# One row of maxima, a residual on GpSimd, 64-wide softmax sums, a later table load and a new order in a four-layer kernel

## What was changed

- The maxima go into a tile of their own (nm1, 128 rows of zeros but for rows 96 to 111), written once; each score block is a second matmul with it, accumulated onto the first. Rows 96 to 111 of qM are written no more by this copy.
- The first layer's residual moves from VectorE to GpSimd; the gate is multiplied into the values once.
- The sums of the second softmax are 64 wide: the two batches go to different rows. `l_sums` has 32 matmuls instead of 16, `l_recips` 8 of 64 columns instead of 4 of 128 in each half.
- `halves` (480 KB) and most of `late` become `later`, issued behind the head weights of all four groups; `late` (343 KB) keeps 322 of its columns (165 KB).
- One GpSimd operation fewer in e_comb. Every engine's order is new.

```diff
-LATE = dict(before=64, gb=EXPERTS, gbias=EXPERTS,
-            b1=EB, gwT=2 * EXPERTS, bo=D, b2=D, lowrow=1, rest=2, idb=P // 2)
-HALVES = dict(sel1=4 * P, selr=PAIRS1 * P, sel3=P, cnt=PAIRS1 * 32)
+LATE = dict(bo=D, rest=2, idb=P // 2)
+LATER = dict(sel1=2 * P, selr=PAIRS1 * P, sel3=P // 2, cnt=PAIRS1 * 32,
+             before=64, gb=EXPERTS, gbias=EXPERTS, b1=EB, gwT=2 * EXPERTS, b2=D, lowrow=1)
...
-                (head_query, (6, 14, 17, 19)),
-                (head_out, (12, 16, 18, 21)),
-                (rope_in, (15,)),
-                (late_in, (13,)),
-                (halves_in, (20,)),
+                (head_query, (8, 14, 17, 18)),
+                (head_out, (12, 16, 19, 20)),
+                (rope_in, (13,)),
+                (late_in, (15,)),
+                (later_in, (21,)),
...
+                g.tensor_scalar(rowgate[:, :], rowhalf, gT[:, 0:1], None, ALU.mult).then_inc(a_vz, 1)
...
+            def a_residual(t, p):
+                g.wait_ge(a_att, 2 * t + 2)
+                g.tensor_tensor(xs[:, t, :], xs[:, t, :], att1[:, p].rearrange("p h i -> p (h i)"), ALU.add).then_inc(a_x, 1)
...
-                a.activation(qM[96:112, p].rearrange("p b h g n -> p (b h) (g n)"),
-                             bank[3][0:16, 0:2 * P].unsqueeze(1).broadcast_to([16, 4, 2 * P]),
-                             ACT.Copy, scale=-1.0 / (S_Q * S_K)).then_inc(a_nm, 1)
+                a.activation(nm1[96:112, p], bank[3][0:16, 0:2 * P], ACT.Copy, scale=-1.0 / (S_Q * S_K)).then_inc(a_nm, 1)
...
-                        last = pe.matmul(bank[4 + j % 2][:, c * D:(c + 1) * D], kM[:, p, b, j % 2, 2 * c:2 * c + 2, :].rearrange("p k n -> p (k n)"),
-                                         qM[:, p, b, j % 2].rearrange("p g n -> p (g n)"), start=True, stop=True)
+                        pe.matmul(into, kept, qM[:, p, b, j % 2].rearrange("p g n -> p (g n)"), start=True, stop=False)
+                        last = pe.matmul(into, kept, nm1[:, p], start=False, stop=True)
...
-                for n, (r, pp, k) in enumerate((r, pp, k) for r in range(2) for pp in range(2) for k in range(4)):
-                    last = pe.matmul(bank[3][32 * k:32 * k + 32, P:2 * P], cnt[:, 4 * r + k, :],
-                                     PT3[:, p, pp, r, k * P:(k + 1) * P], start=(n < 4), stop=(n >= 12))
+                for n, (b, r, pp, k) in enumerate((b, r, pp, k) for b in range(2) for r in range(2) for pp in range(2) for k in range(4)):
+                    last = pe.matmul(bank[3][32 * k:32 * k + 32, P:P + SEQ], cnt[:, b, 4 * r + k, :],
+                                     PT3[:, p, pp, r, k * P + 64 * b:k * P + 64 * b + 64], start=(n < 4), stop=(n >= 28))
...
-                    for k in range(4):
-                        last = pe.matmul(bank[0][:, k * P:(k + 1) * P], selr[:, 4 * c + k, :], rr3[:, p],
+                    for k in range(PAIRS1):
+                        last = pe.matmul(bank[0][:, 64 * k:64 * k + 64], selr[:, c, k, :], rr3[:, p],
                                          start=True, stop=True)
...
-                v.scalar_tensor_tensor(xs[:, t, :], att1[:, p].rearrange("p h i -> p (h i)"), gT[:, 0:1], xs[:, t, :],
-                                       ALU.mult, ALU.add).then_inc(a_x, 1)
...
-                        v.reciprocal(rs3[:, p], bank[3][:, P:2 * P]).then_inc(l_rc, 1)
+                        v.reciprocal(rs3[:, p], bank[3][:, P:P + SEQ]).then_inc(l_rc, 1)
```

More of the change, by code:

```diff
@@ L106, in build @@
         cosT, sinT, cosN, sinN = (tables[:, tables_at[n]] for n in ("cosT", "sinT", "cosN", "sinN"))
[L107 to L110, removed]
-        idb = late[:, late_at["idb"]].bitcast(BF16)
[L112 to L116, removed]
+        before = later[:, later_at["before"]].rearrange("p (a b) -> p a b", a=8)
+        gb, gbias, b1c = (later[:, later_at[n]] for n in ("gb", "gbias", "b1"))
+        bo, rest = (late[:, late_at[n]] for n in ("bo", "rest"))
+        gwT = later[:, later_at["gwT"]].rearrange("p (c e) -> p c e", c=2)
+        b2f = later[0:3 * GATES, later_at["b2"]]
+        idb = late[:, late_at["idb"]].bitcast(BF16)
+        sel1 = later[:, later_at["sel1"]].bitcast(BF16).rearrange("p (a b) -> p a b", a=4)
+        selr = later[:, later_at["selr"]].bitcast(F16).rearrange("p (b a n) -> p b a n", b=2, a=PAIRS1)
+        sel3 = later[:, later_at["sel3"]].bitcast(BF16)
+        lowrow = later[:, later_at["lowrow"]]
+        cnt = later[:, later_at["cnt"]].bitcast(F16).rearrange("p (s a n) -> p s a n", s=2, a=PAIRS1)
         gT = sb("gT", [P, 4])
+        rowgate = sb("rowgate", [P, 2])
         g3s = sb("g3s", [P, 2])
@@ L258, in build @@
         mx1 = m1.take([2, 2, 16])
+        nm1 = m1.take([2, 2 * P], F16)
         PT1 = m1.take([2, 4, 512])
@@ L299, in build @@
         PT3 = m3.take([2, 2, 2, 512], F16)
-        rs3 = m3.take([2, P])
-        rh3 = m3.take([2, P], F16)
-        rr3 = m3.take([2, P], F16)
+        rs3 = m3.take([2, SEQ])
+        rh3 = m3.take([2, SEQ], F16)
+        rr3 = m3.take([2, SEQ], F16)
         rb3 = m3.take([2, 512])
@@ L358, in build @@
         comb = m4.take([2, 8])
-        cres = m4.take([2, 2, 8])
+        cres = m4.take([2, 8])
         cT16 = m4.take([2, P], BF16)
@@ L731, in _ @@
[L731 to L736, removed]
+                (rstd(g, ln1), (1, 3, 5, 12)),
+                (normalise(g, ln1, a_qh), (2, 4, 7, 14)),
+                (a_qnlow, (6, 10, 16)),
+                (zero_values, (8,)),
+                (a_values, (9, 15, 24, 28)),
@@ new lines, in _ @@
+                (a_residual, (18, 22, 30, 36)),
+                (a_keys_late, (11, 17)),
+                (bias_scale, (19,)),
+                (bias_parts, (23, 27, 31)),
+                (router_weights, (51,)),
+                (rstd(g, ln2), (20, 26, 32, 39)),
+                (normalise(g, ln2, f_tr), (21, 29, 35, 43)),
+                (f_rparts, (25, 33, 38, 45)),
+                (b2_scale, (59,)),
+                (f_xbias, (34, 47, 52, 58)),
+                (zero_blocks, (13, 42)),
@@ new lines, in _ @@
+                (f_round, (40, 44, 50, 55)),
+                (l_keys, (41, 37, 46)),
+                (rstd(g, ln3), (48, 53, 57, 62)),
+                (l_values, (54, 49, 56)),
+                (b2_parts, (60, 61, 64)),
+                (l_plow(0), (63, 66, 70, 75)),
+                (l_plow(1), (65, 67, 71, 76)),
+                (l_clow(0), (68, 73, 78, 82)),
+                (l_clow(1), (69, 74, 79, 83)),
+                (rstd(g, ln4), (72, 77, 81, 86)),
+                (e_comb, (80, 84, 90, 93)),
@@ L738, in _ @@
+                (e_low(0), (85, 89, 94, 97)),
+                (e_low(1), (87, 91, 95, 98)),
+                (e_low(2), (88, 92, 96, 99)))
         @block.scalar
@@ L996, in _ @@
[L996 to L1001, removed]
+                (gates, (2,)),
+                (absolute_sum, (8, 15, 22)),
+                (a_nmax, (4, 10, 20, 30)),
+                (a_exps(0), (6, 12, 23, 34)),
+                (a_exps(1), (7, 13, 24, 35)),
@@ new lines, in _ @@
+                (a_exps(2), (9, 17, 26, 37)),
+                (a_exps(3), (11, 18, 27, 38)),
+                (a_oevac, (14, 21, 31, 41)),
+                (u_out, (16, 33, 47, 60)),
+                (v_out, (19, 36, 50, 63)),
+                (ternary_out, (28, 32, 46)),
+                (wa_high, (25, 40, 52, 67)),
+                (wb_high, (29, 43, 55, 71)),
+                (f_xevac, (39, 45, 51, 59)),
+                (f_silu(0), (42, 48, 54, 62)),
+                (f_silu(1), (44, 49, 57, 66)),
@@ L1002, in _ @@
+                (f_hevac, (53, 56, 68, 74)),
+                (l_keys_high, (58, 64)),
+                (normalise(a, ln3, l_tr), (61, 70, 76, 84)),
+                (l_tevac, (65, 72, 79, 87)),
+                (l_qevac(0), (69, 77, 83, 91)),
+                (l_qevac(1), (73, 81, 88, 98)),
+                (l_nmax, (78, 86, 94, 104)),
+                (l_values_high, (75, 85)),
+                (l_exps(0), (80, 90, 100, 108)),
+                (l_exps(1), (82, 93, 101, 109)),
                 (w1_high, (89, 99)),
-                (l_revac(0), (92, 102, 112, 116)),
@@ L1012, in _ @@
[L1012 to L1017 removed]
+                (l_chigh(1), (97, 107, 117, 126)),
+                (w2_high, (113, 127)),
+                (normalise(a, ln4, e_tr), (106, 115, 125, 139)),
+                (e_tevac, (110, 121, 130, 141)),
@@ L1019, in _ @@
+                (e_tanh, (120, 131, 144, 149)),
+                (e_silu(0), (118, 129, 136, 146)),
+                (e_silu(1), (122, 132, 140, 154)),
+                (e_ctev, (128, 137, 148, 152)),
+                (e_silu(2), (123, 134, 145, 155)),
+                (e_high(0), (133, 142, 150, 156)),
+                (e_high(1), (135, 143, 151, 157)),
+                (e_high(2), (138, 147, 153, 158)))
         @block.tensor
@@ new lines, in _ @@
+                (a_trans, (6, 20, 34, 50)),
+                (a_pass1(0), (12, 27, 38, 56)),
+                (a_pass1(1), (14, 28, 42, 59)),
```

(123 more changed lines are left out.)

254 lines of the change are left out of this document (52 added, 202 removed).

## The computation

```python
# first attention: scores = qh @ kh / sqrt(8); softmax; @ vh
# second attention
q_big   = einsum('bshk,hkq->bshq', (x @ Wq.T), w_kc_q)
kv_rope = kv_c * cos + rotate_half(kv_c) * sin
scores  = einsum('bhsr,bhlr->bhsl', q_big @ W_qr, kv_rope @ W_kr)
ctx_c   = einsum('bhsl,bld->bhsd', softmax(scores), kv_rope)
out     = einsum('bhsd,hkd->bshk', ctx_c, w_kc_kv).reshape(b, s, H * K) @ Wo.T
# four layers
x = x + tanh(g_xattn[0]) * attn0(layernorm(x), ctx)
x = x + tanh(g_ffn[0])   * bitlinear_ffn(layernorm(x))
x = x + tanh(g_xattn[1]) * attn1(layernorm(x), ctx)
x = x + tanh(g_ffn[1])   * experts(layernorm(x))
```

## Where the time went without the edit

| | before |
|---|---|
| time, median of 3 | 143.19 us |
| profiled execution | 143.28 us, span 141.5 us on its slowest core |
| spans of the eight cores | 140.3 to 141.5 us |
| PE / DVE / ACT / POOL busy | 126.7 / 117.8 / 108.7 / 94.4 us |
| TensorE clock granted | 1.0 |
| moved | 17.29 MB |

### Its profile

One profiled execution on the slowest core, in us unless ns is written; L12 is line 12 of the kernel. 1 busy time (PEld: TensorE's weight loads), 2 busy tenths in 40 slices (PEclk: granted clock), 3 DMA queues, 4 the chain that ended last, 5 costly groups with the idle time before them and its releaser, 6 DMA issues.

```text
span 141.5 us, 4774 instructions; the slowest of 8 cores (140.3 to 141.5 us)
## 1 busy us (share of the span) xinstructions
PE 126.7 (90%) x1854; PEld 96.4 (68%) x1858; DVE 117.8 (83%) x281; ACT 108.7 (77%) x210; POOL 94.4 (67%) x166
## 2 busy tenths in 40 slices
PE   0897799968989799899999899989999999999992
PEld 0354445543654566677988788857899989999981
DVE  6677978999988999989989899969998989885521
ACT  3122999999989986688769899979798985946820
POOL 3565383899376778799663737588448569588750
PEclk9999999999999999999999999999999999999999
DMA  3799999999999950000082920000000000010111
GB/s 112 155 208 299 362 332 321 251 241 359 233 266 220 288 212 8 5 0 7 0 306 107 325 87 5 0 5 0 5 2 5 2 5 0 0 44 0 42 37 37
DMA packets 4342, 17.29 MB, mean 122 GB/s; under 512 B 520, under 2 KB 1928, under 8 KB 3168
## 3 DMA queue, kind: packets, MB, share of 16 engines
q1 hardware_dynamic: 4320, 16.99, 40.8%
HBM read 16.46 MB, written 0.52 MB: 120 GB/s over the span
## 4 chain that ended last, share of the span: by engine, by line
PE 61%; DMA 21%; SPq 7%; ACT 4%; issue 3%; POOL 2%; DVE 1%; DVEq 0%
DMA arena<-in_WCO 21%; PE bank L1447 11%; PE bank L1481 10%; PE bank L1390 8%; PE bank L1273 5%; PE bank L1212 5%; PE bank L1238 3%; PE bank L1378 2%; PE bank L1070 2%; PE bank L1322 2%; POOL arena L703 2%; PE bank L1051 2%; SPq L431 2%; PE bank L1358 1%; PE bank L1080 1%
## 5 line engine op out<-in xcount | busy, mean ns | idle before, releaser
L1447 PE MATMUL bank<-arena,w1T 128*128 128x128 f16 x264 | 16.3, 219 | 0.1
L1447 PEld LDWEIGHTS bank<-arena,w1T 128*128 128x128 f16 x264 | 15.2, 98 | 0.3 <-issue 0.2
L1481 PE MATMUL bank<-w2T,arena 128*128 128x256 f16 x132 | 15.2, 272 | 0.0
L687 POOL TENSOR_TENSOR arena<-arena 128x512 f16<-128x512 f32 (+1 forms) x12 | 13.1, 1104 | 2.9 <-ACT arena L970 2.8
L212 POOL TENSOR_TENSOR arena<-arena,half 128x1 f32<-128x1 f32 x16 | 9.1, 571 | 8.9 <-DVE arena L201 8.8
L703 POOL TENSOR_TENSOR arena<-arena 128x512 f16<-128x512 f32 x8 | 9.4, 1187 | 7.5 <-ACT arena L904 7.3
L958 ACT ACTIVATE arena<-bank,late 128x128 f32<-128x128 f32 x44 | 12.7, 374 | 1.9 <-DVE arena L1867 1.5
L1481 PEld LDWEIGHTS bank<-w2T,arena 128*128 128x128 f16 x132 | 12.8, 98 | 1.4
L1649 DVE TENSOR_REDUCE arena<-bank 128x8 f32<-128x512 f32 x16 | 10.6, 684 | 2.2 <-PE bank L1117 2.2
L1273 PE MATMUL bank<-arena,wA 128*128 128x128 f16 x192 | 12.2, 219 | 0.0
L1273 PEld LDWEIGHTS bank<-arena,wA 128*128 128x128 f16 x192 | 11.3, 98 | 0.5
(11 more groups left out here) (216 smaller groups left out, 364.9 us busy)
## 6 DMA issues: line engine op xcount, KB each, us to landing
arena<-in_WCO SPq DMA_DIRECT2D x3, 1152.0 KB, 20.4
arena<-in_w SPq DMA_DIRECT2D x3, 1024.0 KB, 13.2
arena<-in_DC SPq DMA_DIRECT2D x3, 576.0 KB, 20.7
arena<-in_w1T SPq DMA_DIRECT2D x1, 1408.0 KB, 6.8
arena<-in_w2T SPq DMA_DIRECT2D x1, 1408.0 KB, 7.1
w2T<-in_WCO SPq DMA_DIRECT2D x1, 1152.0 KB, 31.0
rope<-in_rope SPq DMA_DIRECT2D x1, 640.0 KB, 24.9
w1T<-in_DC SPq DMA_DIRECT2D x1, 576.0 KB, 26.3
```

What stands on the lines that cost most here:

```text
L687: g.tensor_tensor(hs[:, p, 1, part], hf[:, p, part], hs[:, p, 0, part], ALU.subtract).then_inc(e_hs, 1)
L1447: last = pe.matmul(bank[HID4[(p + c) % 2]][:, (j - j0) * P:(j - j0 + 1) * P], w1T[:, wp, k, j * P:(j + 1) * P], xT4[:, p, xp, k, :], start ...
L1481: last = pe.matmul(bank[OUT4[t]][:, 0:D], hs[:, p, hp, j * P:(j + 1) * P], w2T[:, wp, j, :], start=False, stop=(j == EB - 1 and n == 2))
```

## Forecast, written ahead of the run

It took TensorE to bound the kernel after the last weights arrive at 40.4 us, with waits on loads and other engines before. Terms: 0.6 + 0.7 + 0.3 - 0.8 = 0.8 us faster, 142.4 us, range 140.8 to 144.0.

## On the chip

The edit cost 2.2% of the run time.

The changed kernel takes 146.39 us (median of 4 runs, 145.66 to 147.08) against 143.26 us for the kernel before (4 runs, 143.08 to 143.45): ratio 1.0217, 95% interval 1.0158 to 1.0277. It is slower by 3.1 us, where 0.8 us faster was forecast. The profiled execution took 145.97 us.

The account below looks back on a forecast made before the run.

Parts of the forecast that it names:

- cost side: Added TensorE matmuls: 32 score matmuls (3.5 us, mostly ahead of 40.4 us) counted as nothing, narrow sums and spreading near 0.8 us.
- the order of the late loads: Load queue: head weights have 178 KB less ahead of them, about 0.65 us at 281 GB/s.
- 0.6 us off the arrival at 40.4 us: Head group 1's output weights, the last arrival TensorE waits for, land earlier through lighter ScalarE, VectorE and loads: 0.6 us gained.
- 0.7 us of idle time given back between 40 and 50 us: Of TensorE's 1.5 us idle there, lighter VectorE and ScalarE and the new order give back perhaps 0.7 us.
- 0.3 from shorter VectorE work: Reciprocal (955 ns) and two successors halve, 0.8 us less VectorE a tile; TensorE seldom waits there, so 0.3 us gained.
- 0.8 us for the narrow matmuls: Behind 60 us, sums (32 for 16) and spreading (8 for 4), if issue-limited, cost 0.2 us a tile each way.
- Nothing for the 32 added score matmuls: Their 3.5 us of TensorE, nearly all ahead of 40.4 us, fall where idle time and warming matmuls are: no cost counted.
- The way to slower: Narrow matmuls each cost as much as wide ones, 3.1 us in four tiles, giving 144.7 us; chance of slower 0.23.

## Review

### Why the prediction was wrong

The forecast was 0.8 us faster; the kernel became 3.1 us slower (ratio 1.0217, 1.0158 to 1.0277). The cause is two disturbances that the forecast did not contain. Both strike some cores more than others, and the slowest core sets the time. They are shown by taking both away: with the 256 KB of x loaded behind the first keys and the early table again, the statistics of that x again later in VectorE's queue, and the expert weights not loaded, the changed kernel took 0.9974 of the time of before (0.9932 to 1.0015). With only the loads of x and VectorE's statistics of it put back it took 1.0151 of it, with only the expert loads left out 1.0141.

1. **TensorE's instructions arrive late.** Around 80 us its next block of instructions is fetched while 1408 KB of expert weights are in flight, and the fetch starts only about when that load runs out; with the loads left out it started after some 1960 TensorE records instead of 2123 to 2235, and no core stopped. Before, TensorE came to the block 3.7 us after its fetch started (on one core, at 84.8 us; 2.6 us or more on all eight) and had it by then. The changed program has more instructions on the way and comes to the same count at 81.3 us, 3.5 us earlier, while the fetch is held back by the same load. As TensorE goes on 2.2 to 2.7 us after the fetch starts, it stops for 0.6 to 2.5 us on seven cores of eight, always after the same 2231 or 2235 records. On two of the three cores with the longest stops (1.67 and 2.49 us) the granted clock then was at 1.2 GHz for 3.4 us, and 24 matmuls took 2.6 us instead of 1.5. From the first sums to the last matmul the kernel before took 58.9 us on each core, the changed one 59.4 to 62.7, and with the expert loads left out 59.4 on every core of three profiles. The step of the forecast that failed here is its cost side: it priced the added matmuls by their time on TensorE alone (nothing for the score matmuls, 0.8 us for the narrow ones) and put no price on where their number brings the instruction fetch.

2. **The first transposes wait behind a larger load.** The change moved 256 KB of x ahead of the keys and of the 103 KB table with the identity, and put that tile's statistics ahead of the first queries on VectorE. TensorE then waited for one of two things: for the table, which landed as late as 9.45 us instead of at about 6 us, or for VectorE, whose queue had stood 1.1 and 1.6 us on two cores until that x had landed. The first transposes began at 6.8 to 9.5 us instead of 6.6 to 7.1, and the first sums of the second attention came at 77.5 to 80.9 us, spread over 3.4 us instead of 1.2. This part alone, made in the kernel before, costs 1.4% (ratio 1.0138, 1.0073 to 1.0204) with the time behind the first sums unmoved at 58.9 us. The loads and the statistics were never moved apart from each other, so their shares stay open. The forecast spoke of the order of the late loads (178 KB less ahead of the head weights) and had no term for the order of the first six.

3. **0.6 us off the arrival at 40.4 us.** Right in size where the front was not late: the first matmuls with group 1's output weights came at 38.8 us on an undisturbed core, 39.5 us on that core before. But the load was only a part of the reason: of the eight cores before only two waited for it (0.7 and 0.3 us), and the forecast had read the slowest. Part of the 0.7 us is 8 matmuls of the first attention (`a_weighted`) and 2 of `l_trans` that the new order puts behind this place instead of ahead of it.

4. **0.7 us of idle time given back between 40 and 50 us, 0.3 from shorter VectorE work.** From that place to the first sums an undisturbed core idled 1.0 us instead of 1.7, but it had 0.5 us more work there (the matmuls just named), so the stretch shrank from 39.4 to 39.3 us. Together the terms of 0.6 and 0.7 us stand against 0.8 to 1.4 us by which the first sums came earlier on three undisturbed cores. The VectorE and ScalarE instructions did shrink (maxima copy from 1012 to 372 ns, where about 400 was said; reciprocal from 955 to 558, not to half), but from the first sums on the kernel never took less than 59.4 us against 58.9, so the 0.3 us is not to be seen there. The half microsecond lost instead is a stop of 0.6 us ahead of the second tile's sums, on every core where the block came in time. TensorE waits there for GpSimd's low part of the tile's exponentials: on all 24 cores profiled without the expert loads the sums began 0.10 us after that operation ended. The residual left VectorE and takes 636 ns on GpSimd.

5. **0.8 us for the narrow matmuls.** Mis-sized: they cost almost nothing. At the same place of the program on one core the sums and the first spreading of a tile read, before and changed:

```profile
85.94 0.41 PE L1343 MATMUL bank<-arena,halves 128*32 128x128 f16 x16
86.28 0.86 PE L1322 MATMUL bank<-arena,kbd 64*64 64x256 f16 x24
89.92 0.39 PE L1358 MATMUL bank<-arena,halves 128*128 128x128 f16 x4
90.24 0.41 PE L1291 MATMUL bank<-kbd,arena 128*64 128x128 f16 x8
```

```profile
85.35 0.42 PE L1355 MATMUL bank<-arena,later 128*32 128x64 f16 x32 [0.59 <-issue]
85.70 0.86 PE L1334 MATMUL bank<-arena,kbd 64*64 64x256 f16 x24
89.50 0.40 PE L1370 MATMUL bank<-arena,later 128*128 128x64 f16 x8
89.83 0.41 PE L1303 MATMUL bank<-kbd,arena 128*64 128x128 f16 x8
```

From the first of them to the next work pass 0.35 us for 32 narrow sums and 0.34 for 16 wide, and 0.33 us for 8 narrow spreadings and 0.32 for 4 wide: an estimate from these of 0.01 us a group, three groups a tile, makes some 0.1 us in four tiles. The pieces of the chain (0.34 and 0.22 us for the wide ones) cannot be set beside 0.42 and 0.34 for the narrow ones, because a piece is cut off where the next work begins. With the old widths put back the second half took 60.3 us at best, so that in this order of work the narrow form, with its shorter VectorE work, is a gain of 0.9 us or more over the wide one.

6. **Nothing for the 32 added score matmuls.** Their time on TensorE cost the undisturbed cores no lead in the front. What they cost was outside the sum: with their weight loads they are 64 more TensorE instructions ahead of the late block, and with the widths of the sums put back a stop of 0.4 to 1.5 us was still there. No run took the second score matmuls themselves out.

7. **The way to slower** that was named, narrow matmuls as dear as wide ones, giving 144.7 us, was not what happened: their time was measured as above, and the loss came from the two disturbances.

For a core with neither disturbance the sum came near, in part by luck. With both taken away, three cores of the profiled execution ended at 139.7 us, where the best before ended at 140.3: 0.6 us, and the forecast said 0.8. The net 0.5 us that it expected to lose behind the first sums (0.3 gained, 0.8 lost) were lost there, but to the wait for GpSimd and not to narrow matmuls. In the time of the whole kernel that gain is within the noise (0.9932 to 1.0015).

Open is how much of the clock's fall each length of stop brings: stops of 1.67 us were followed by it on one core and not on another.

### What to carry to other kernels

On a kernel that runs on eight cores, read every core's span and cut it into parts: the best core alone would have shown no loss here (140.1 us, 140.3 before). When a TensorE queue is made denser, look at where its instruction packets fall beside large loads, since a fetch that waits for a load to drain becomes a stop with no named releaser. And a large load that is needed later must not be issued ahead of a small table that the first work needs, nor the work on it be queued ahead of that work.

### What the runs showed of the hardware

- An instruction packet of 16,384 bytes started within 1.0 us of the end of a 1408 KB load on all cores of the changed kernel, for both expert loads; when the loads were left out, the second one started at 78.3 to 79.5 us instead of 78.9 to 83.7. TensorE went on 2.2 to 2.7 us after its start, though the packet itself took 0.9 to 1.2 us.
- A stop of 1.5 us (one core, with the old front and the wide sums put back) was followed by 3.4 us at the lower clock level, while one of 1.67 us on another core was not.
- The same 103 KB table, issued at 2.56 us behind 256 KB, took from 3.7 to 6.9 us to land on the eight cores of one execution.
- Matmuls of 64 columns behind weight loads of their own: from the first to the next work 0.35 us for 32 with 128x32 weights, where 16 of 128 columns took 0.34, and 0.33 us for 8 with 128x128 weights, where 4 of 128 columns took 0.32.
